# Expert stage: the tile table is stored and loaded from SyncE's queue, and the down weights are asked for after it

## The chip, the cores and the metric

One core of one Trainium2 chip runs the whole program in one launch. The metric is the device time of that launch in microseconds; the number quoted for a kernel is the median of several runs. The kernel before takes 2543.39 us (three runs: 2538.61, 2543.39 and 2545.72 us).

## The reference

Eight sequences of 256 tokens, 256 wide, pass through four pairs of a mixer and a feed-forward part, each followed by a residual and a layer norm. The change lies in the feed-forward part of the second pair, a mixture of 32 large and 16 small experts of which every token takes its best four (two neighbouring large experts share a small one):

```python
def _routing(x2d, gate_w):
    logits = x2d @ gate_w.T
    rw = softmax(logits); scores = sigmoid(logits)
    _, sel = top_k(scores, 4)
    w = take_along_axis(rw, sel, axis=-1)
    return w / w.sum(axis=-1, keepdims=True), sel

def _moe(x2d, Wg, Wu, Wd, cw):
    g = einsum('th,ehi->eti', x2d, Wg)
    u = einsum('th,ehi->eti', x2d, Wu)
    a = silu(g) * u * cw.T[:, :, None]
    return einsum('eti,eih->th', a, Wd)

large = _moe(x, Wg, Wu, Wd, cw_large)        # 32 experts, 96 wide
small = _moe(x, cWg, cWu, cWd, cw_small)     # 16 experts, 128 wide
out = large + 0.05 * small
x = layernorm(x + out)
```

## The kernel before

The program is a row of stages, each written as one instruction stream per engine, with a barrier of all engines between two stages. Waits are on semaphores that the program sets by hand; nothing reorders the streams, so the order in the code is the order on each engine and on each engine's DMA queue.

The expert stage (`l1_ffn`) does not multiply every token with every expert. During the attention stage before it, the four chosen experts of each token are found and GpSimd scatters a token's row to a place in `moe_x_rows` in DRAM, one indirect DMA per 128 rows and choice (`scatter`, L1331, issued at L1337). The last 12 of these 64 scatters are issued at the head of the expert stage, four before and eight after the routing of the last sequence is known. Each counts up `rows_out`.

At the head of the stage VectorE finishes the routing of the last sequence and works out a table with one row per tile of 128 gathered tokens (95 tiles): the first row to read, the large expert, the small expert. The table is `tabi`, 128 x 4 integers, one tile per partition, and its end is `tab_ready` (L1642). To be read by the sequencers, it has to lie in one partition, so it goes through DRAM: it is stored to `tab_dram` (the profile calls it `moe_tiles`), and loaded twice, as `rowi` (read by SyncE) and `rowp` (read by TensorE). In the kernel before, ScalarE's stream does this:

```python
act.wait_ge(tab_ready, 1)
nc.scalar.dma_start(tab_dram, tabi[:, :]).then_inc(tab_stored, 16)
act.wait_ge(tab_stored, 16)
for dst in (rowi, rowp):
    nc.scalar.dma_start(dst[:, :], tab_dram....).then_inc(tab_loaded, 16)
act.wait_ge(sub_ready, 1)
nc.scalar.activation(ex[:, :, :], ex[:, :, :], ACT.Exp).then_inc(ex_ready, 1)
```

The last two lines are a link of another chain, the combine weights: VectorE subtracts the row maxima from all logits (L1644, L1645, `sub_ready`), ScalarE takes the exponentials (L1577, `ex_ready`), and VectorE goes on with the weights `wk` and the places `back` where each token finds its results (L1649 to L1677). Only behind all of that stands VectorE's part of the first tile.

SyncE's stream in the stage begins with the load of the large experts' down weights `dL` (L1439, 3 MB in 96 rows of 32 KB), then waits for `tab_loaded` and `rows_out`, and then, per tile, reads the first row from `rowi` (L1446), asks for the tile's 128 rows `xl` (L1447, six tiles ahead), and stores the results (L1451).

Per tile TensorE transposes the rows (`turn_tile`, L1503), multiplies with the gate and up weights of the tile's experts (`gate_up`, L1520 and L1523), transposes the activations (`turn_a`, L1534) and multiplies with the down weights (`down`, L1547 for `dL`, L1548 for the small expert). ScalarE copies the transposed rows and takes the silu (L1580, L1589, L1590), VectorE makes the product `a` (L1720, L1721) and copies its transpose (L1729). TensorE's order is `gate_up(t)`, `turn_tile(t+2)`, `turn_a(t-1)`, `down(t-2)`. The first `down` waits for `down_loaded`. Beside tiles 8 to 73 VectorE also quantizes weights of a later stage, which GpSimd loads into `routes_raw` (L1476) from the moment that `back` is done.

Of the kernel before, what the change touches and what calls it, by code (L numbers as in the profile page):

```python
# [1356 lines left out]
def l1_ffn(nc, sh, w):  # L1357


    _, E, EI = w["L1_ffn_Wg"].shape  # L1360
    _, SE, SI = w["L1_ffn_cWg"].shape
    SMALL_SCALE = 0.05
    TT = ITEMS * NT
# [5 lines left out]
    with ExitStack() as ctx:  # L1369
# [35 lines left out]
        tabi = ph.sb("tabi", [P, 4], I32)  # L1405
        rowi = ph.sb("rowi", [1, P * 4], I32)
        rowp = ph.sb("rowp", [1, P * 4], I32)
# [3 lines left out]
        a = [ph.sb(f"a{n}", [P, 2, P]) for n in range(2)]  # L1411
# [17 lines left out]
        tab_dram = nc.dram_tensor("moe_tiles", (P, 4), I32).ap()  # L1429
# [6 lines left out]

        @block.sync
        def _(sp):
            sp.dma_start(dL[:, :, :], w["L1_ffn_Wd"]).then_inc(down_loaded, 16)  # L1439
            sp.wait_ge(tab_loaded, 32)  # L1440
            sp.wait_ge(routes.rows_out, 16 * TT * TOPK)
            for t in range(TILES + XL):
                if t < TILES:
                    if t >= XL:
                        sp.wait_ge(xt_turned, t - XL + 1)
                    r = sp.value_load(rowi[0:1, 4 * t:4 * t + 1], min_val=0, max_val=E * ROOM)  # L1446
                    sp.dma_start(xl[t % XL][:, :], x_rows[bass.ds(r, P), :]).then_inc(x_in[t % XL], 16)  # L1447
                if t >= XL:
                    q = t - XL
                    sp.wait_ge(y_kept, q + 1)  # L1450
                    sp.dma_start(y_rows[q * P:(q + 1) * P, :], yo[q % YO][:, :]).then_inc(rows_back[q % YO], 16)  # L1451
            for n in range(YO):
                sp.wait_ge(rows_back[n], 16 * len(range(n, TILES, YO)))
# [114 lines left out]
        @block.scalar  # L1568
        def _(act):
            routing.keep(act, 0, 0)  # L1570
            act.wait_ge(tab_ready, 1)
            nc.scalar.dma_start(tab_dram, tabi[:, :]).then_inc(tab_stored, 16)
            act.wait_ge(tab_stored, 16)
            for dst in (rowi, rowp):
                nc.scalar.dma_start(dst[:, :], tab_dram.rearrange("t c -> (t c)").rearrange("(a n) -> a n", a=1)).then_inc(tab_loaded, 16)
            act.wait_ge(sub_ready, 1)
            nc.scalar.activation(ex[:, :, :], ex[:, :, :], ACT.Exp).then_inc(ex_ready, 1)  # L1577
            def keep_tile(t):
                act.wait_ge(xt_turned, t + 1)
                nc.scalar.copy(xt[t % 2][:, :, :].rearrange("p k t -> p (k t)"), XT[t % 2][:, 0:KC * P]).then_inc(xt_kept, 1)  # L1580

            keep_tile(0)
            keep_tile(1)
            for t in range(TILES + 2):
                if t < TILES:
                    act.wait_ge(gu_ready, t + 1)
                    if t >= 2:
                        act.wait_ge(a_ready, t - 1)
                    nc.scalar.activation(s[t % 2][:, 0:EI], GU[t % 2][:, 0:EI], ACT.Silu)  # L1589
                    nc.scalar.activation(s[t % 2][:, EI:EI + SI], GU[t % 2][:, 2 * EI:2 * EI + SI], ACT.Silu).then_inc(silu_ready, 1)  # L1590
                if t + 2 < TILES:
                    keep_tile(t + 2)
                if t >= 2:
                    q = t - 2
                    act.wait_ge(down_ready, q + 1)
                    if q >= YO:
                        act.wait_ge(rows_back[q % YO], 16 * (q // YO))
                    nc.scalar.copy(yo[q % YO][:, :], YP[q % 2][:, 0:D]).then_inc(y_kept, 1)
# [2338 lines left out]
```

## Time and profile before

| what | value |
|---|---|
| median of three runs | 2543.39 us |
| lowest and highest run | 2538.61 and 2545.72 us |
| the profiled execution's own time | 2540.14 us |
| span of its profile | 2538.4 us |
| mean granted TensorE clock | 0.936 of full speed |
| TensorE busy (matmul) | 2207.6 us, 87% |
| VectorE busy | 1672.1 us, 66% |
| ScalarE busy | 1449.6 us, 57% |
| GpSimd busy | 864.6 us, 34% |

Times in the trace are microseconds from the start of the span. The expert stage is the stretch from 894.7 to about 1202 us. A timeline row gives the start, the length, the engine, the source line, the operation with what it writes and reads, how many instructions were merged, and in brackets how long the engine had been idle and what ended that. `SPq` and `ACTq` are DMA issues and other sequencer work of SyncE and ScalarE. A tile is called by its number: `gate_up(0)` is that of tile 0.

### The profile page before, as it was taken

What the parts mean: (1) busy time and instruction counts of PE and PEld (TensorE: products, weight loads), DVE (VectorE), ACT (ScalarE), POOL (GpSimd) and SP (SyncE); (2) the same over time, 40 slices, a digit from 0 to 9 for tenths busy, and PEclk for the clock granted to TensorE, in tenths of its full rate; (3) what the DMA queues carried; (4) which work ended last, traced back from release to release, by engine and by line L of the source; (5) the groups of instructions that cost most, each with busy time, mean ns of one, the idle gap of its engine ahead of it and who ended that gap; (6) DMA issues with size and microseconds to landing.
All of it is one profiled execution on the core that took longest, in us unless ns stands there. A gap on an engine that the chain in (4) does not pass through costs nothing. (4 is left out here: it accounts for less than half of the span.)

```text
span 2538.4 us, 47638 instructions
## 1 busy us (share of the span) xinstructions
PE 2207.6 (87%) x16423; PEld 1931.7 (76%) x16423; DVE 1672.1 (66%) x4005; ACT 1449.6 (57%) x3812; POOL 864.6 (34%) x887
## 2 busy tenths in 40 slices
PE   6887979999999849999478988899696899996997
PEld 5776868999999839998256766677685576765997
DVE  5785868888888745552488887778364555554554
ACT  5775547777777613333477676776242666563442
POOL 3321110011111220000678787768486243422000
PEclk8998989999999969999689999999798999997999
DMA  4000110000000653332411111000400000000001
GB/s 150 1 1 17 49 53 18 2 18 18 18 18 18 207 141 115 119 103 88 135 41 49 51 51 47 34 34 1 119 1 1 1 1 1 1 1 1 1 1 34
DMA packets 74223, 111.77 MB, mean 44 GB/s; under 512 B 16026, under 2 KB 59666, under 8 KB 72868
## 3 DMA queue, kind: packets, MB, share of 16 engines
q1 hardware_dynamic: 66352, 87.22, 10.7%
q0 software_dynamic: 7488, 21.50, 2.6%
q8 instruction: 136, 2.23, 0.4%
q14 instruction: 99, 0.81, 0.1%
q10 hardware_dynamic: 148, 0.01, 0.0%
HBM read 79.73 MB, written 28.97 MB: 43 GB/s over the span
## 5 line engine op out<-in xcount | busy, mean ns | idle before, releaser
L1921 POOL TENSOR_TENSOR l2a_hb<-l2a_hb,l2a_Cb 128x1024 f32<-128x1024 f32 x128 | 303.1, 2379 | 117.3 <-DVE l2a_hb L2402 116.5
L2402 DVE TENSOR_TENSOR_SCAN l2a_hb<-l2a_dA,l2a_dB 128x1024 f32<-128x1024 f32 x128 | 289.2, 2275 | 72.0 <-PE l2a_dB L2008 27.4
L2243 ACT ACTIVATE l2a_dA<-l2a_delta,l2a_An 128x255 f32<-128x255 f32 x512 | 214.5, 498 | 26.3 <-DVE l2a_delta L2331 13.8
L2008 PE MATMUL l2a_dB<-l2a_diag,l2a_dxT 64*128 64x128 f32 x2048 | 187.8, 305 | 26.1 <-DVE l2a_hb L2402 13.3
L2008 PEld LDWEIGHTS l2a_dB<-l2a_diag,l2a_dxT 64*128 64x128 f32 x2048 | 138.9, 193 | 89.3 <-PE l2a_dB L2008 37.1
L964 PE MATMUL l1a_QK<-l1a_xh,early_wqkv_h 128*128 128x256 f32 x512 | 146.6, 286 | 1.5 <-DVE l1a_xl L128 1.5
L964 PE MATMUL l1a_QK<-l1a_xh,early_wqkv 128*128 128x256 f32 x512 | 144.1, 281 | 0.0
L964 PE MATMUL l1a_QK<-l1a_xl,early_wqkv_h 128*128 128x256 f32 x512 | 143.9, 281 | 0.0
L2028 PE MATMUL l2a_YS<-ident,l2a_hb 128*128 128x128 f32 x1024 | 140.4, 283 | 1.0 <-POOL l2a_hb L1921 1.0
L1223 ACT ACTIVATE l1a_ex<-l1a_S,l1a_nm 128x256 f32<-128x256 f32 x256 | 119.3, 471 | 36.7 <-DVE l1a_nm L1275 36.7
L2028 PEld LDWEIGHTS l2a_YS<-ident,l2a_hb 128*128 128x128 f32 x1024 | 115.1, 144 | 12.1 <-POOL l2a_hb L1921 1.2
L1720 DVE TENSOR_TENSOR l1f_a<-l1f_s,l1f_GU 128x96 f32<-128x96 f32 x95 | 24.1, 254 | 140.0 <-ACT l1f_s L1590 140.0
L1258 DVE TENSOR_TENSOR l1a_qkl<-l1a_QK,l1a_qkh 128x512 fp32r<-128x512 f32 x128 | 87.9, 687 | 38.9 <-ACT l1a_qkh L1198 37.4
L3086 ACT COPY l3a_eT<-l3a_PT 128x512 f32<-128x512 f32 x96 | 56.8, 591 | 91.3 <-PE l3a_PT L2969 91.3
L3220 DVE TENSOR_REDUCE l3a_mx<-l3a_S 128x2 f32<-128x512 f32 (+1 forms) x96 | 65.6, 683 | 62.1 <-PE l3a_S L2923 62.1
L1337 POOL DMA_INDIRECT moe_x_rows<-X,routes_idx x64 | 63.7, 996 | 116.9 <-PE l1a_QK L964 86.9
L3077 ACT ACTIVATE l3a_ex<-l3a_S,l3a_nm 128x128 f32<-128x128 f32 (+1 forms) x256 | 90.6, 435 | 21.7 <-DVE l3a_nm L3223 21.6
L1523 PE MATMUL l1f_GU<-routes_over_high,l1f_xt 128*128 x380 | 99.7, 386 | 0.0
L964 PEld LDWEIGHTS l1a_QK<-l1a_xh,early_wqkv_h 128*128 128x128 f32 x512 | 97.3, 190 | 1.9 <-issue 1.9
L964 PEld LDWEIGHTS l1a_QK<-l1a_xl,early_wqkv_h 128*128 128x128 f32 x512 | 97.6, 191 | 0.0
L964 PEld LDWEIGHTS l1a_QK<-l1a_xh,early_wqkv 128*128 128x128 f32 x512 | 97.2, 190 | 0.0
L1215 ACT ACTIVATE l1a_pr<-l1a_ex,l1a_rz 128x256 f32<-128x256 f32 x128 | 65.2, 510 | 50.5 <-DVE l1a_rz L1266 47.6
(734 smaller groups left out, 7703.7 us busy)
## 6 DMA issues: line engine op xcount, KB each, us to landing
l2a_Cb<-c_rows SPq DMA_DIRECT2D x8, 2048.0 KB, 7.5
l1f_xl<-moe_x_rows SPq DMA_DIRECT2D x95, 128.0 KB, 2.0
moe_y_rows<-l1f_yo SPq DMA_DIRECT2D x95, 128.0 KB, 1.7
first_raw<-in_L_attn_w_qkv_dram SPq DMA_DIRECT2D x18, 256.0 KB, 2.8
moe_x_rows<-X SPq DMA_DIRECT2D x1, 4224.0 KB, 17.2
l1f_dL<-in_L_ffn_Wd_dram SPq DMA_DIRECT2D x1, 3072.0 KB, 16.9
X<-in_L_attn_x_dram SPq DMA_DIRECT2D x8, 256.0 KB, 6.0
routes_raw<-in_L_attn_w_o_dram SPq DMA_DIRECT2D x4, 512.0 KB, 4.2
```

Source lines behind the costliest of these rows:

```text
L964: ins = pe.matmul(out, a, b, start=(first and n == 0), stop=(last and n == len(passes) - 1), **more)
L1215: nc.scalar.activation(pr0[:, h % 2, :], ex[:, h % 2, 0, :], ACT.Copy, scale=rz[:, h % 2, 0:1]).then_inc(probs_ready, 1)
L1223: last = nc.scalar.activation(ex[:, h % 2, j, :], S[h % 2][:, j * SEQ:(j + 1) * SEQ], ACT.Exp, bias=nm[:, h % 2, j:j + 1], scale=SCALE, ac ...
L1258: nc.vector.tensor_tensor(qkl[:, h % 2].rearrange("p n t -> p (n t)"), QK[h % 2][:, :], qkh[:, h % 2].rearrange("p n t -> p (n t)").bitcas ...
L1523: last = nc.tensor.matmul(GU[t % 2][:, 2 * EI:2 * (EI + SI)], xt[t % 2][:, kc, :], wS[:, kc, :, bass.ds(small, 1), :], start=(kc == 0), st ...
L1921: nc.gpsimd.tensor_tensor(h[:, :, :], h[:, :, :], Cb[p][:, s0:s0 + UN, :], ALU.mult).then_inc(hc_ready, 1)
L2008: last = nc.tensor.matmul(out[:, m:m + 2, j * P + a:j * P + a + HP], dxT[q][a:a + HP, j, c * P:(c + 1) * P], diag[q][a:a + HP, j, s0 + m:s ...
L2028: last = nc.tensor.matmul(YS[j][:, c * P:(c + 1) * P], hb[u % RING][:, n, j * P:(j + 1) * P], sh.ident[:, :], is_transpose=True, start=Fal ...
L2243: last = nc.scalar.activation(dA[(i * NU + u) % DAS][:, n, 1:SEQ], delta[q][:, c, 1:SEQ], ACT.Exp, scale=An[:, c, s0 + n:s0 + n + 1])
L2402: nc.vector.tensor_tensor_scan(flat(hb[u % RING]), flat(dA[(i * NU + u) % DAS]), dB[u % 2][:, :], 0.0, ALU.mult, ALU.add).then_inc(scanned, 1)
L3077: last = nc.scalar.activation(ex[:, b % NB, cols], S[b % 3][:, cols], ACT.Exp, bias=nm[:, b % NB, n:n + 1])
L3220: nc.vector.tensor_reduce(mx[:, b % NB, 0:nh], S[b % 3][:, :].rearrange("p (h k) -> p h k", h=nh), AX_X, ALU.max).then_inc(max_ready, 1)
```

## The change

The wait for the table, its store, the wait for the store and the two loads leave ScalarE's stream and stand at the head of SyncE's stream in this stage. The load of the down weights, which stood there first, comes behind them. No instruction is added or taken away, and no semaphore changes.

```diff
         @block.sync
         def _(sp):
+            sp.wait_ge(tab_ready, 1)
+            sp.dma_start(tab_dram, tabi[:, :]).then_inc(tab_stored, 16)
+            sp.wait_ge(tab_stored, 16)
+            for dst in (rowi, rowp):
+                sp.dma_start(dst[:, :], tab_dram.rearrange("t c -> (t c)").rearrange("(a n) -> a n", a=1)).then_inc(tab_loaded, 16)
             sp.dma_start(dL[:, :, :], w["L1_ffn_Wd"]).then_inc(down_loaded, 16)
             sp.wait_ge(tab_loaded, 32)
             sp.wait_ge(routes.rows_out, 16 * TT * TOPK)
...
         def _(act):
             routing.keep(act, 0, 0)
-            act.wait_ge(tab_ready, 1)
-            nc.scalar.dma_start(tab_dram, tabi[:, :]).then_inc(tab_stored, 16)
-            act.wait_ge(tab_stored, 16)
-            for dst in (rowi, rowp):
-                nc.scalar.dma_start(dst[:, :], tab_dram.rearrange("t c -> (t c)").rearrange("(a n) -> a n", a=1)).then_inc(tab_loaded, 16)
             act.wait_ge(sub_ready, 1)
             nc.scalar.activation(ex[:, :, :], ex[:, :, :], ACT.Exp).then_inc(ex_ready, 1)
```

SyncE at the head of the expert stage, before (in front the source line; `l1f_` marks names of this stage):

```order
L1437 UNCONDITIONAL_BRANCH
L1439 DMA l1f_dL<-in_L_ffn_Wd_dram 96x8192
L1446 TENSOR_LOAD l1f_rowi
L1446 ISA x2
L1447 ISA
L1447 DMA l1f_xl<-moe_x_rows 128x256
```

and with the change, whose lines are five further down from there on:

```order
L1437 UNCONDITIONAL_BRANCH
L1440 DMA moe_tiles<-l1f_tabi 128x4
L1443 DMA l1f_rowi<-moe_tiles 1x512
L1443 DMA l1f_rowp<-moe_tiles 1x512
L1444 DMA l1f_dL<-in_L_ffn_Wd_dram 96x8192
L1451 TENSOR_LOAD l1f_rowi
L1451 ISA x2
L1452 ISA
L1452 DMA l1f_xl<-moe_x_rows 128x256
```

The load of `dL` moves from the first place on SyncE's queue to the fourth, directly ahead of the row loads `xl`.

ScalarE at the same place, before:

```order
L3775 COPY l1f_xT<-l1f_AT 128x512
L1572 DMA moe_tiles<-l1f_tabi 128x4
L1575 DMA l1f_rowi<-moe_tiles 1x512
L1575 DMA l1f_rowp<-moe_tiles 1x512
L1577 ACTIVATE l1f_ex<-l1f_ex 128x512
L1580 COPY l1f_xt<-l1f_T 128x256
```

and with the change:

```order
L3775 COPY l1f_xT<-l1f_AT 128x512
L1577 ACTIVATE l1f_ex<-l1f_ex 128x512
L1580 COPY l1f_xt<-l1f_T 128x256
L1580 COPY l1f_xt<-l1f_Y 128x256
```

The exponentials of the combine weights now stand directly behind the copy of the routing, with no DMA and no wait for one between.

## Rows read from the trace of the kernel before

**Rows 1.** Timeline of ScalarE: the table's store, its first load, the exponentials.
```profile
906.52 0.35 ACTq L1572 DMA_DIRECT2D moe_tiles<-l1f_tabi  x1
915.19 0.48 ACTq L1575 DMA_DIRECT2D l1f_rowi<-moe_tiles  x1
...
915.97 0.63 ACT L1577 ACTIVATE l1f_ex<-l1f_ex 128x512 f32<-128x512 f32 x1 [19.52 <-DMA moe_tiles<-l1f_tabi]
```

**Rows 2.** Timeline of VectorE: before and after its wait for the exponentials, and tile 0.
```profile
907.12 0.69 DVE L1645 TENSOR_TENSOR l1f_ex<-routes_raw,l1f_nm 128x512 f32<-128x512 f32 x1
916.63 0.20 DVE L1649 TENSOR_SCALAR l1f_spot<-routes_idx 128x64 f32<-128x64 uint32 x1 [8.82 <-ACT l1f_ex L1577]
...
934.72 0.25 DVE L1720 TENSOR_TENSOR l1f_a<-l1f_s,l1f_GU 128x96 f32<-128x96 f32 x1
```

**Rows 3.** Timeline of SyncE: its first issue of the stage, and the row loads.
```profile
894.69 0.35 SPq L1439 DMA_DIRECT2D l1f_dL<-in_L_ffn_Wd_dram  x1
918.15 7.03 SPq L1447 DMA_DIRECT2D l1f_xl<-moe_x_rows  x7
```

**Rows 4.** Source line 1441, SyncE's wait for the scatters: length in ns, first and last start.
```profile
L1441 SPq EVENT_SEMAPHORE  x1: 17/17/17, 916.2 to 916.2; - x1
```

**Rows 5.** Source line 1446 up to 920 us, SyncE reading the table.
```profile
L1446 SPq TENSOR_LOAD <-l1f_rowi x3: 276/281/476, 917.2 to 919.7; - x3
```

**Rows 6.** Timeline of TensorE over the first tiles.
```profile
920.23 0.66 PE L1503 MATMUL l1f_T<-ident,l1f_xl 128*128 128x128 f32 x2 [19.13 <-DMA l1f_xl<-moe_x_rows]
...
929.18 0.38 PE L1503 MATMUL l1f_Y<-ident,l1f_xl 128*128 128x128 f32 x2
935.22 0.69 PE L1534 MATMUL l1f_AT<-ident,l1f_a 128*128 128x128 f32 x2 [5.66 <-DVE l1f_a L1721]
...
940.12 0.81 PE L1520 MATMUL l1f_GU<-routes_over_low,l1f_xt 128*128 x4
...
942.94 0.81 PE L1520 MATMUL l1f_GU<-routes_over_low,l1f_xt 128*128 x4
```

**Rows 7.** DMA issues: engine, count, KB each, median us from issue to landing.
```profile
l1f_xl<-moe_x_rows SPq DMA_DIRECT2D x95, 128.0 KB, 2.0
...
l1f_dL<-in_L_ffn_Wd_dram SPq DMA_DIRECT2D x1, 3072.0 KB, 16.9
...
routes_raw<-in_L_attn_w_o_dram SPq DMA_DIRECT2D x4, 512.0 KB, 4.2
...
routes_over_high<-in_L_ffn_cWd_dram SPq DMA_DIRECT2D x4, 512.0 KB, 8.1
...
c_rows<-l2a_bc SPq DMA_DIRECT2D x8, 16.0 KB, 1.5
...
moe_tiles<-l1f_tabi ACTq DMA_DIRECT2D x1, 2.0 KB, 8.6
```

**Rows 8.** DMA queues from 898.3 to 902.3 us: packets, MB, share of 16 engines; then issues.
```profile
q1 hardware_dynamic: 19, 0.62, 70.6%
q0 software_dynamic: 1, 0.00, 0.5%
...
moe_x_rows<-X,routes_idx POOLq DMA_INDIRECT x3
```

**Rows 9.** DMA queues from 902.3 to 908.3 us.
```profile
q1 hardware_dynamic: 47, 1.54, 107.8%
q0 software_dynamic: 39, 0.13, 9.9%
```

**Rows 10.** Timeline of GpSimd: the last two scatters, and the first loads for the quantizer.
```profile
910.23 0.96 POOL L1337 DMA_INDIRECT moe_x_rows<-X,routes_idx  x1 [0.30 <-issue]
911.49 0.96 POOL L1337 DMA_INDIRECT moe_x_rows<-X,routes_idx  x1 [0.30 <-issue]
...
935.10 1.64 POOL L1476 DMA_DIRECT2D routes_raw<-in_L_ffn_w_gate_up_dram  x2 [22.07 <-DVE moe_back L1677]
```

**Rows 11.** Windows of 1 us: busy time per engine, granted TensorE clock, DMA share, GB/s.
```profile
933.00:934.00 1.00, 0.00 (x0) 0.00 (x0) 1.00 (x12) 0.00 (x0) 0.00 (x0) 0.50 0.00 0
```

## Prediction

> **What bounds the kernel now.** The page's chain of waits covers only the last stage, so I read the head of the expert stage engine by engine. First ScalarE's timeline [rows 1]: the table's store is issued at 906.52, the moment the table is ready, lands 8.6 us later [rows 7], and only then do the two loads and the exponentials follow; these end at 916.6. Then VectorE [rows 2]: it has done its subtraction by 907.81, sits idle for 8.82 us because the exponentials stand behind that store, and comes to tile 0 only at 934.72. Then SyncE [rows 3 to 5]: `dL` goes out at 894.69; the scatters are in at 916.2, the table is there at 917.2, and the first rows are asked for at 918.15. Then TensorE [rows 6]: rows come at 920.23, the work that needs no VectorE ends at 929.18 + 0.38 = 929.56, and it waits 5.66 us for VectorE's product until 935.22. From `gate_up(3)` at 940.12 on, tiles follow every 942.94 - 940.12 = 2.82 us without a gap, so whatever moves `gate_up(3)` moves the end of the stage, and the stages behind it, by as much.
>
> So two chains meet in tile 0, and **VectorE's is the last by 5.66 us**. The reader should see that the change helps this chain surely, and ask what it does to the other one, the rows.
>
> **The change, part by part.** *The exponentials* no longer wait for a DMA. ScalarE takes them when VectorE's subtraction ends: 907.81 + 0.63 [rows 1] is about 908.5 instead of 916.6, so VectorE is 8.1 us earlier and reaches tile 0 at 934.72 - 8.1 = 926.6. Nothing on ScalarE stands behind the removed waits except this and the copies of tile 0, which wait for TensorE anyway.
>
> *The store* goes out from SyncE at about 906.5, since SyncE has nothing else to do. Its landing is bounded by 1.5 us (a small store to DRAM, c_rows) and the 8.6 us of now. I take 2.0, near the lower end: in the trace of before the store ran beside the 3 MB of `dL`, which now isn't asked for yet; only scatters are under way. The store is in at 908.5, the two loads go out (0.48 us for the first [rows 1]), and take 2.0 us as now (915.19 to 917.2 [rows 1, 5]): the table is there at 910.5, 6.7 us earlier.
>
> *The down weights* pay for it. They go out behind the loads at about 909.3 instead of 894.69, and with 16.9 us [rows 7] land at 926.2 instead of 911.6. TensorE's first use of them lies between `turn_a(0)` at 935.22 and `gate_up(3)` at 940.12 [rows 6], so `down(0)` itself doesn't wait. But two others do.
>
> First, the **row loads stand behind `dL` on the same queue**. That a transfer waits there for those ahead shows in the small down weights: 512 KB behind other loads take 8.1 us, another 512 KB load 4.2 us [rows 7]. So rows asked for at any time before 926.2 land at 926.7 or so at the earliest (the half us is an estimate, a fraction of the 2.0 us that 128 KB take by themselves).
>
> Second, **the scatters**. In the trace `dL` holds them back: from 898.3 to 902.3 queue 1 moved 19 packets and the scatters' queue 0 a single one, though three scatters were issued in that time [rows 8]; in the 6 us after that it was 47 to 39 [rows 9]. Now `dL` starts as the last scatters are issued, the last one at 911.49 to 912.45 [rows 10], with one more at 910.23, 1.26 us ahead of it. Those two meet `dL` as the first two did before, and the wait for `rows_out`, over at 916.2 now [rows 4], lasts until between about 923 and 927.2 (at worst 1 us behind the end of `dL`, an estimate: a backlog of most of the 12 scatters took 4.6 us, from `dL`'s landing at 911.6 to 916.2). From there it is 0.95 us to the issue (917.2 to 918.15) and 2.08 us to TensorE's start (918.15 to 920.23): 930.2 at the latest.
>
> The Trainium skill, "DMA: Bandwidth & Descriptors", section "Queues, rings and completion order", says that each DMA engine takes turns between its queues packet by packet. The second window agrees, with 47 to 39; the first, with 19 to 1, doesn't. By that rule the two scatters would be through before `dL` ends, rows would come at 926.7, and the sum below would be -1.0 us instead of +0.8.
>
> So TensorE's first transpose, call it T, is not at 920.23 but between 926.7 and 930.2; **I take 928.5**, the middle, since either of the two reasons alone is enough for most of it.
>
> *What TensorE then does.* From T it works through as now, 929.56 - 920.23 = 9.33 us, to `turn_a(0)`. VectorE was ready at 926.6, so there is no 5.66 us gap. Closing the gap also keeps the clock: in the gap the granted clock fell to 0.50, that is 1.2 GHz [rows 11], and TensorE took 940.12 - 935.22 = 4.90 us from `turn_a(0)` to `gate_up(3)`, which at the pace of later tiles are 2.82 + 0.22 = 3.04 (0.22 for `turn_a`, an estimate from transposes at full clock). So `gate_up(3)` comes at T + 12.4, and the change breaks even at T = 940.12 - 12.4 = 927.7. With T = 928.5 the sum is **+0.8 us**; with the ends of T, -1.0 and +2.5.
>
> *GpSimd's first loads* of 1 MB for the quantizer follow VectorE's chain and go out near 926.9 instead of 935.10 [rows 10], into the row loads. I cost this at nothing, since tile 1's rows are needed after tile 0's and each later tile has some 3 us; if the cover fails, it is up to 1.5 us, an estimate: rows that take 2.0 us by themselves would take up to twice that, less some half us of slack.
>
> **The sum**: the profiled execution took 2540.14 us, so it would be 2540.9; it lies 3.25 below the median of the runs, and against the median, 2543.4, the forecast is **2544.2 us**. About 0.3%, 7.6 us, is what a measurement can tell from no change here; the gain on VectorE's chain (8.1 us) would just show, but is given back by the rows.
>
> **The rivals.** *A: the row loads and scatters are not held up by `dL`.* Then rows come about 917.5 (last scatter issued by 912.45, some 2 us to land, 3.0 to T), TensorE is through with its first part at 926.9, and VectorE's 926.6 plus 0.5 for the product gives `turn_a(0)` at 927.1 and `gate_up(3)` at 930.1: -10.0 us, 2533.4. For it: small row loads need few packets. Against it: rows 8, and the 8.1 us in rows 7. 6%.
>
> *B, slower: the store is no quicker from SyncE.* If the scatters and not `dL` made the store take 8.6 us, the table comes at 917.2 as now, `dL` goes out at about 915.9 and lands at 932.8, rows behind it at 933.3, `gate_up(3)` at 945.7: +5.6, and +6.8 with the quantizer's 1 MB, which would then fall into `dL` itself: 2550.2. It is above the 0.3% only when the store takes some 10 us. For it: scatters are issued up to 912.45, and the store landed when their backlog was nearly drained. Against it: scatters alone ask for 128 KB every 1.26 us, and other small transfers land in 1.5 to 2.0. 6%. The Trainium skill, same page, section "Issuing engines are not separate DMA queues", says that all issuing engines' DMAs run on the same 16 engines, and moving an issue saves its issue time alone; by that, the new queue would leave the store at 8.6 us, which is this rival. No row tests the queue apart from its place in time.
>
> *C: `rows_out` is held up more than I allow*, three scatters instead of two, and the quantizer's loads fall into the rows: T near 931 and 1.5 us more, +4.8: 2548.2. 18%.
>
> **How the numbers follow.** The forecast's own case has 70%, C 18%, A 6%, B 6%. Faster by over 0.3% is A and a little of unforeseen: 0.07. Slower by over 0.3% is half of B and the tail of C: 0.06. The rest, 0.87, is within 0.3%. The range takes in the forecast's -1.0 to +2.5, C and B above, and below half of the spread of the runs: 2538.0 to 2550.5; A is left out.
>
> **What would show it.** Exponentials at about 907.9 and no wait of VectorE there; the store's landing near 2 us, `dL`'s issue near 909; SyncE's wait for `rows_out` ending at 923 or later; TensorE's first transpose between 926.7 and 930.2, its wait then for rows and not for VectorE; no fall of the granted clock between the first tiles. I am wrong if rows come before 924, or the store takes over 5 us, or `gate_up(3)` is more than 4 us away from 940.

## The result, and the profile after

Over 22 runs of each, the changed kernel takes 2545.34 us and the kernel before 2541.43 us, medians that lie closer together than the runs of one kernel do (2535.16 to 2549.39 us for the kernel before). The ratio is **1.0015, with a 95% interval of 1.0008 to 1.0022**: the change costs 2.0 to 5.6 us, about 3.8. That is inside the 0.3% that were called no change, on the slow side, and inside the range of the prediction. The median of the kernel before is 2 us lower than that of the three runs that the forecast started from (2543.39 us). The profiled execution of the changed kernel took 2548.04 us, with a span of 2546.3 us.

SyncE's timeline in the changed kernel, where [rows 3] showed the down weights first:

```profile
906.20 0.34 SPq L1440 DMA_DIRECT2D moe_tiles<-l1f_tabi  x1
907.63 0.32 SPq L1443 DMA_DIRECT2D l1f_rowi<-moe_tiles  x1
...
908.27 0.33 SPq L1444 DMA_DIRECT2D l1f_dL<-in_L_ffn_Wd_dram  x1
926.92 7.07 SPq L1452 DMA_DIRECT2D l1f_xl<-moe_x_rows  x7
```

The store is issued when the table is ready, the loads follow 1.43 us later instead of 8.67 [rows 1], and the down weights go out at 908.27. But the first rows are asked for at 926.92, where it was 918.15. What SyncE waited for in between is line 1446, the scatters (same columns as [rows 4]):

```profile
L1446 SPq EVENT_SEMAPHORE  x1: 17/17/17, 925.9 to 925.9; - x1
```

The DMA issues from 903 to 912 us, with KB and median us to landing, show eight of these scatters, half of which land within 4 us:

```profile
l1f_dL<-in_L_ffn_Wd_dram SPq DMA_DIRECT2D x1, 3072.0 KB, 17.2
moe_x_rows<-X,routes_idx POOLq DMA_INDIRECT x8, 4.0
moe_tiles<-l1f_tabi SPq DMA_DIRECT2D x1, 2.0 KB, 1.4
```

The same view from 908.3 to 912.5 us counts only the last four, under way beside the down weights, and they took 14.5 us (median). The prediction had counted on two:

```profile
moe_x_rows<-X,routes_idx POOLq DMA_INDIRECT x4, 14.5
```

ScalarE, then VectorE, in the changed kernel, which answer to [rows 1, 2]:

```profile
907.53 0.63 ACT L1577 ACTIVATE l1f_ex<-l1f_ex 128x512 f32<-128x512 f32 x1 [11.39 <-DVE l1f_ex L1645]
```

```profile
908.19 0.19 DVE L1649 TENSOR_SCALAR l1f_spot<-routes_idx 128x64 f32<-128x64 uint32 x1 [0.70 <-ACT l1f_ex L1577]
...
926.17 0.20 DVE L1677 TENSOR_SCALAR moe_back<-l1f_top 128x64 uint32<-128x64 f32 x1
938.87 0.26 DVE L1720 TENSOR_TENSOR l1f_a<-l1f_s,l1f_GU 128x96 f32<-128x96 f32 x1 [12.51 <-ACT l1f_s L1590]
```

VectorE's wait for the exponentials is 0.70 us instead of 8.82, its chain ends at 926.37, and then it is idle for 12.51 us: the roles are exchanged, the rows are now the last. TensorE shows it, beside [rows 6]:

```profile
929.86 0.66 PE L1508 MATMUL l1f_T<-ident,l1f_xl 128*128 128x128 f32 x2 [29.08 <-DMA l1f_xl<-moe_x_rows]
933.31 0.69 PE L1508 MATMUL l1f_Y<-ident,l1f_xl 128*128 128x128 f32 x2 [2.79 <-DMA l1f_xl<-moe_x_rows]
...
941.03 0.38 PE L1539 MATMUL l1f_AT<-ident,l1f_a 128*128 128x128 f32 x2
...
944.07 0.81 PE L1525 MATMUL l1f_GU<-routes_over_low,l1f_xt 128*128 x4
```

The first transpose is 9.6 us later than in the kernel before, and there is a second wait, 2.79 us for tile 1's rows, whose load is the slowest of the seven with 5.2 us (2.0 in [rows 7]). `gate_up(3)` starts at 944.07 instead of 940.12. The table was ready 0.32 us earlier in this execution (906.20, 906.52), so the head of the stage takes 4.27 us longer, and that is the size of the loss. The last `down` of the stage with `dL` starts at 1204.5 where it was 1200.6, later by as much once the 0.32 us are added.

### The profile page after: what moved, and what is told of

The parts are those of the page before. It is cut to its first block and busy times, and to the rows that moved or that the text cites. A ratio compares the mean times of both kernels' runs of the same rounds, so it can differ in the third digit from the quotient of the medians.

```text
span 2546.3 us, 47638 instructions
## 1 busy us (share of the span) xinstructions
PE 2207.1 (87%) x16423; PEld 1931.0 (76%) x16423; DVE 1671.5 (66%) x4005; ACT 1449.7 (57%) x3812; POOL 865.8 (34%) x887
## 3 DMA queue, kind: packets, MB, share of 16 engines
q1 hardware_dynamic: 66500, 87.23, 10.8%
## 5 line engine op out<-in xcount | busy, mean ns | idle before, releaser
L1258 DVE TENSOR_TENSOR l1a_qkl<-l1a_QK,l1a_qkh 128x512 fp32r<-128x512 f32 x128 | 88.0, 687 | 37.5 <-ACT l1a_qkh L1198 35.8
```

What stands on the lines that cost most here:

```text
L1258: nc.vector.tensor_tensor(qkl[:, h % 2].rearrange("p n t -> p (n t)"), QK[h % 2][:, :], qkh[:, h % 2].rearrange("p n t -> p (n t)").bitcas ...
```

## The experiments

All times in the table are microseconds after the table was ready, which is the moment of the store's issue (for `e2_exp_first`, where the store comes behind the exponentials, it is the end of VectorE's last instruction on the table, line 1642: 904.72 + 0.15). "Scatters in" is the end of SyncE's wait for them; where the trace has no row for it, the next thing that SyncE does stands in its place, the first read of the table at 928.4 us in `e5_order_only` and the issue of the down weights in `e8_rows_then_down`. All rows are of one profiled execution each; "tile 1" is how far the second tile's transposes start behind the first's. The ratio is that of timed runs (12 of each experiment, 5 of `e7_first_split`) to runs of the kernel before on the same chip.

| kernel | scatters in | first transpose | tile 1 | gate_up(3) | against before | ratio (95%) |
|---|---|---|---|---|---|---|
| before | 9.7 | 13.7 | +1.1 | 33.6 | | |
| the change | 19.7 | 23.7 | +3.5 | 37.9 | +4.3 | 1.0015 (1.0008 to 1.0022) |
| e1_down_first | 9.2 | 13.3 | +1.0 | 24.1 | -9.6 | 0.9965 (0.9952 to 0.9978) |
| e2_exp_first | 10.8 | 15.3 | +1.0 | 26.8 | -6.8 | 0.9971 (0.9957 to 0.9984) |
| e3_raw_late | 19.6 | 23.1 | +0.8 | 33.9 | +0.3 | 0.9990 (0.9978 to 1.0002) |
| e4_down_on_act | 19.8 | 23.9 | +3.4 | 37.5 | +3.9 | 1.0003 (0.9991 to 1.0016) |
| e5_order_only | 21 | 26.7 | +1.7 | 39.7 | +6.1 | 1.0033 (1.0021 to 1.0045) |
| e6_split_late | 15.8 | 19.0 | +1.1 | 30.3 | -3.3 | 0.9981 (0.9971 to 0.9990) |
| e7_first_split | 8.4 | 11.6 | +1.0 | 24.0 | -9.6 | 0.9956 (0.9943 to 0.9969) |
| e8_rows_then_down | 8.4 | 25.9 | +0.5 | 36.6 | +3.0 | 1.0020 (1.0010 to 1.0030) |

0.001 of the ratio is 2.5 us. The theory: two chains meet in tile 0, VectorE's and that of the rows; taking the table out of ScalarE's way helps the first, and the new place of the down weights costs the second more than was to be had.

**e1_down_first: only the order undone.** The table stays on SyncE's queue, the down weights are asked for first.

```diff
+            sp.dma_start(dL[:, :, :], w["L1_ffn_Wd"]).then_inc(down_loaded, 16)
             sp.wait_ge(tab_ready, 1)
...
-            sp.dma_start(dL[:, :, :], w["L1_ffn_Wd"]).then_inc(down_loaded, 16)
```

> The change with one part undone: the table stays on SyncE's queue, but the down weights are asked for first again, ahead of the wait for the table. Theory (the down weights' new place holds up scatters and rows; the queue that the table is on matters little): the store lands only behind the 3 MB, at 912 to 916, the table is read at about 917, the first transpose starts at 920 to 921 as in the kernel before, and since the exponentials no longer wait, gate_up(3) starts at about 932.6 instead of 940.1: -7 to -8 us against the kernel before, ratio 0.997. Rival (taking the table to SyncE's queue is itself what costs): ratio 1.001 to 1.002 as with the whole change.

SyncE's timeline, then TensorE's:

```profile
907.75 0.35 SPq L1441 DMA_DIRECT2D moe_tiles<-l1f_tabi  x1
915.96 0.30 SPq L1444 DMA_DIRECT2D l1f_rowi<-moe_tiles  x1
```

```profile
921.02 0.66 PE L1508 MATMUL l1f_T<-ident,l1f_xl 128*128 128x128 f32 x2 [18.69 <-DMA l1f_xl<-moe_x_rows]
...
928.67 0.38 PE L1539 MATMUL l1f_AT<-ident,l1f_a 128*128 128x128 f32 x2
...
931.80 0.81 PE L1525 MATMUL l1f_GU<-routes_over_low,l1f_xt 128*128 x4
```

Beside the 3 MB the store takes 8.2 us again, now on SyncE's queue, the rows come as early as in the kernel before, and nothing waits for VectorE: -9.6 us in the trace, 0.9965 in the runs. The queue costs nothing; the order does. It is more than the expected 7 to 8 mainly because TensorE needs 10.8 us from its first transpose to `gate_up(3)` (921.02 to 931.80) and not the 12.4 of the prediction: it works on with no wait longer than 1.04 us, and its granted clock goes from 0.50 (1.2 GHz) to 1.00 (2.4 GHz) while it does, between 926 and 927 us (windows with the columns of [rows 11]):

```profile
926.00:927.00 1.00, 1.00 (x6) 0.82 (x5) 0.96 (x12) 0.08 (x1) 0.00 (x0) 0.71 0.39 107
927.00:928.00 1.00, 1.00 (x7) 0.97 (x7) 0.96 (x11) 0.60 (x3) 0.00 (x0) 1.00 0.08 27
```

**e2_exp_first: the kernel before, with the exponentials moved ahead of the table in ScalarE's stream.** Both queues and the order on SyncE are as they were.

```diff
+            act.wait_ge(sub_ready, 1)
+            nc.scalar.activation(ex[:, :, :], ex[:, :, :], ACT.Exp).then_inc(ex_ready, 1)
             act.wait_ge(tab_ready, 1)
...
-            act.wait_ge(sub_ready, 1)
-            nc.scalar.activation(ex[:, :, :], ex[:, :, :], ACT.Exp).then_inc(ex_ready, 1)
```

> The kernel before, with only the exponentials moved ahead of the wait for the table in ScalarE's stream; both DMA queues as before, down weights first. Theory (VectorE's chain was the last of the two, by 5.66 us): the store is issued about 2 us later but lands at 915 as before, rows at 920 to 921, VectorE done with its chain at about 926.6; gate_up(3) at about 932.6, -7 to -8 us, ratio 0.997. Rival (VectorE's wait is covered by something else that comes as late): no change, ratio 1.000.

The store goes out 1.4 us after the table is ready and is in at 915.05, and VectorE's wait is gone (0.70 us). ScalarE's timeline:

```profile
906.24 0.35 ACTq L1574 DMA_DIRECT2D moe_tiles<-l1f_tabi  x1
915.05 0.48 ACTq L1577 DMA_DIRECT2D l1f_rowi<-moe_tiles  x1
```

-6.8 us in the trace, a little less than the expected 7 to 8, and 0.9971 in the runs, an interval that overlaps with that of `e1_down_first`: most of the gain is there without any change of queue. TensorE's first transpose is now the later of the two chains, 2.0 us behind that of `e1_down_first`, as the store went out 1.4 us later and took 0.6 us more.

The store's 8.8 us here (906.24 to 915.05) end well behind the down weights, which went out at 893.07, took 16.8 us and were in at 909.9. In the kernel before, too, these are in at 894.69 + 16.9 = 911.6 [rows 3, 7] and the store 3.5 us later. Its queue (q10) had moved no packet up to 910 us; from 911.4 to 914 it moved 136 of its 148, beside the scatters (q0) that had piled up behind the down weights:

```profile
q0 software_dynamic: 277, 0.76, 107.2%
q10 hardware_dynamic: 136, 0.00, 3.0%
```

So the store seems to be held up twice, by the down weights themselves and by the scatters that they leave behind; the two were not tried apart.

**e3_raw_late: the change, with the quantizer's first loads held back.**

```diff
             pool.wait_ge(back_ready, 1)
+            pool.wait_ge(xt_turned, 6)
             load_raw(0)
```

> The whole change, with the quantizer's first loads on GpSimd held back until six tiles have been transposed. Theory (they delay tile 1's rows): the second tile's rows come about 1.1 us behind the first's as in the kernel before, instead of 3.45 us; gate_up(3) some 2.3 us earlier than with the change, ratio to the kernel before 1.0006 (1.000 to 1.001). Rival (the rows of tile 1 are late because the down weights' queue has not drained): gap still 3 us or more, ratio 1.0015.

TensorE's timeline; the table was ready at 909.00 here:

```profile
932.11 0.66 PE L1509 MATMUL l1f_T<-ident,l1f_xl 128*128 128x128 f32 x2 [28.54 <-DMA l1f_xl<-moe_x_rows]
932.87 0.69 PE L1509 MATMUL l1f_Y<-ident,l1f_xl 128*128 128x128 f32 x2
```

Tile 1 follows 0.76 us behind tile 0 instead of 3.45, and tile 0 itself is 0.5 us earlier, counted from the table. `gate_up(3)` gains 4.0 us against the whole change, more than the expected 2.3, and nearly all of its loss: +0.3 us is left. Of the 4.0 us, 2.7 are tile 1's and 0.5 tile 0's. The other 0.8 lie between tile 1's transposes and `gate_up(3)`, 10.0 us here (932.87 to 942.85) and 10.8 in the changed kernel (933.31 to 944.07), and there the clock differs: the changed kernel, with the idle 2.79 us after its first transposes, has 0.50 until 940 us, and this one 1.00 from 938 on (windows of the changed kernel, then of this one):

```profile
939.00:940.00 1.00, 1.00 (x5) 1.00 (x4) 0.33 (x2) 0.22 (x1) 0.00 (x0) 0.50 0.00 0
940.00:941.00 1.00, 1.00 (x7) 0.85 (x6) 0.00 (x0) 0.00 (x0) 0.00 (x0) 1.00 0.00 0
```

```profile
936.00:938.00 2.00, 2.00 (x7) 1.53 (x7) 0.00 (x0) 0.01 (x1) 0.00 (x0) 0.51 0.45 130
938.00:940.00 2.00, 2.00 (x14) 1.85 (x13) 0.45 (x2) 0.88 (x5) 0.00 (x0) 1.00 0.01 2
```

The runs agree (0.9990, with 1 in the interval, which doesn't touch that of the whole change). So the collision of GpSimd's 1 MB with the rows is what turned a draw into a loss. GpSimd's timeline in the changed kernel, and its DMA issues from 926 to 936 us, show the two side by side, the row loads landing in 2.9 us (median) where [rows 7] has 2.0:

```profile
926.66 1.63 POOL L1481 DMA_DIRECT2D routes_raw<-in_L_ffn_w_gate_up_dram  x2 [12.95 <-DVE moe_back L1677]
```

```profile
routes_raw<-in_L_ffn_w_gate_up_dram POOLq DMA_DIRECT2D x2, 512.0 KB, 5.1
l1f_xl<-moe_x_rows SPq DMA_DIRECT2D x7, 128.0 KB, 2.9
```

**e4_down_on_act: the change, with the down weights on ScalarE's queue**, behind the exponentials, so that the row loads have a queue without them.

```diff
-            sp.dma_start(dL[:, :, :], w["L1_ffn_Wd"]).then_inc(down_loaded, 16)
...
             nc.scalar.activation(ex[:, :, :], ex[:, :, :], ACT.Exp).then_inc(ex_ready, 1)
+            nc.scalar.dma_start(dL[:, :, :], w["L1_ffn_Wd"]).then_inc(down_loaded, 16)
```

> The whole change, with the down weights asked for on ScalarE's queue behind the exponentials (about 908), so that the row loads no longer stand behind them on one queue. Theory A (the scatters, held up by the 32 KB packets, are what is late): SyncE's wait for the scatters still ends at about 925.5, first transpose at about 930, ratio 1.001 to 1.002. Theory B (the row loads wait for the down weights on their own queue): rows come by 920, gate_up(3) near 932, ratio 0.997.

```profile
L1445 SPq EVENT_SEMAPHORE  x1: 17/17/17, 924.8 to 924.8; - x1
```

The source line of SyncE's wait for the scatters ends at 924.8, 19.8 us after the table was ready (904.98), as in the whole change (19.7), and the first transpose is as late. Theory A holds: the scatters decide. About the queue of the row loads the run says nothing, as they are asked for at 925.88, when the down weights have landed (906.31 + 17.7 = 924.0). The trace has +3.9 us; the runs, 0.9991 to 1.0016, can't tell that from no change.

**e8_rows_then_down: the change, with the wait for the scatters ahead of the down weights.** This takes the scatters out of the down weights' way and leaves the row loads behind them.

```diff
+            sp.wait_ge(routes.rows_out, 16 * TT * TOPK)
             sp.dma_start(dL[:, :, :], w["L1_ffn_Wd"]).then_inc(down_loaded, 16)
             sp.wait_ge(tab_loaded, 32)
-            sp.wait_ge(routes.rows_out, 16 * TT * TOPK)
```

> The whole change, with SyncE's wait for the scatters moved ahead of the issue of the down weights: these go out only once the scatters are in, directly ahead of the row loads. Theory (row loads stand behind the down weights on the same queue): the wait for the scatters ends at 914 to 916, the down weights land 15 to 17 us later, and the first transpose comes no earlier than that, 930 to 933; gate_up(3) 4 to 8 us later than in the kernel before, ratio 1.0015 to 1.003. Rival (row loads slip between the rows of the down weights): first transpose at 918 to 922, VectorE is the last, gate_up(3) near 931, ratio 0.9965.

SyncE's timeline, the landing of the down weights (us, the last number), and TensorE's timeline:

```profile
915.54 0.33 SPq L1445 DMA_DIRECT2D l1f_dL<-in_L_ffn_Wd_dram  x1
916.90 17.84 SPq L1452 DMA_DIRECT2D l1f_xl<-moe_x_rows  x7
```

```profile
l1f_dL<-in_L_ffn_Wd_dram SPq DMA_DIRECT2D x1, 3072.0 KB, 17.1
```

```profile
932.99 0.66 PE L1508 MATMUL l1f_T<-ident,l1f_xl 128*128 128x128 f32 x2 [31.27 <-DMA l1f_xl<-moe_x_rows]
```

Undisturbed, the scatters are in 8.4 us after the table. The rows are asked for at 916.90, the down weights land at 915.54 + 17.1 = 932.6, and the first transpose starts at 932.99, 0.4 us behind that: the row loads wait for the 3 MB ahead of them. That it is the shared queue that makes them wait isn't shown: in the changed kernel the scatters, on another queue, were held up nearly as long (14.5 us), and no run has the row loads beside the down weights on a queue of their own. `gate_up(3)` is 3.0 us later than in the kernel before, a little less than expected, as tile 1's rows come with tile 0's (+0.5). Each of the two hold-ups is enough by itself.

**e5_order_only: the table on ScalarE's queue, only the down weights moved**, behind SyncE's wait for the loaded table.

```diff
-            sp.dma_start(dL[:, :, :], w["L1_ffn_Wd"]).then_inc(down_loaded, 16)
             sp.wait_ge(tab_loaded, 32)
+            sp.dma_start(dL[:, :, :], w["L1_ffn_Wd"]).then_inc(down_loaded, 16)
             sp.wait_ge(routes.rows_out, 16 * TT * TOPK)
```

> The other half of the change alone: the table stays on ScalarE's queue with the exponentials behind it, and only the down weights go to the later place, behind SyncE's wait for the loaded table. Theory (the place of the down weights decides, not the queue): the store from ScalarE's queue also lands in 1.0 to 1.5 us now, the down weights go out some 1.3 us later than in the whole change, SyncE's wait for the scatters ends about 17 to 18 us after that, gate_up(3) 4 to 6 us later than in the kernel before; ratio 1.002. Rival (SyncE's queue is what makes the store quick): the store takes 5 us or more from ScalarE's queue and the ratio is 1.003 or above.

ScalarE's timeline:

```profile
907.42 0.35 ACTq L1572 DMA_DIRECT2D moe_tiles<-l1f_tabi  x1
908.86 0.48 ACTq L1575 DMA_DIRECT2D l1f_rowi<-moe_tiles  x1
```

From ScalarE's queue, too, the store is in after 1.44 us when no down weights are ahead of it. They go out 2.6 us later than in the whole change, twice what was expected, since SyncE now waits for the table's landing and not for the store's; the rest follows: +6.1 us, just above the 4 to 6 expected. The ratio, 1.0033, lies where the rival had it; what rules the rival out is the store's 1.44 us. The 8.6 us of before were the down weights' doing, not the queue's.

**e6_split_late and e7_first_split: rows of 8 KB instead of 32 KB.** The down weights are asked for in four pieces, once at the place of the change, once first (otherwise as in `e1_down_first`).

```diff
-            sp.dma_start(dL[:, :, :], w["L1_ffn_Wd"]).then_inc(down_loaded, 16)
+            for e in range(0, E, 8):
+                sp.dma_start(dL[:, e:e + 8, :], w["L1_ffn_Wd"][:, e:e + 8, :]).then_inc(down_loaded, 16)
...
-                    pe.wait_ge(down_loaded, 16)
+                    pe.wait_ge(down_loaded, 16 * 4)
```

> The whole change, with the down weights asked for in four pieces of eight experts, so that a row is 8 KB in place of 32 KB; same bytes, same place on the queue. Theory A (the length of a packet is what holds the scatters back, one turn each): SyncE's wait for the scatters ends by 917 to 920, row loads then only stand behind the rest of the down weights, first transpose at 917 to 925, gate_up(3) 2 to 8 us earlier than in the kernel before, ratio 0.997 to 0.999. Theory B (the amount of bytes ahead is what counts): the wait still ends at about 925, ratio 1.0015.

> The down weights first again and the table on SyncE's queue, as in the first experiment, but in four pieces of 8 KB rows. Theory (two chains now end together: rows at 13.3 us after the store's issue, VectorE ready at 20.7 us after it): rows come earlier than in the first experiment, by 1 to 4 us, but VectorE is the last, so gate_up(3) gains no more than 0.5 us; ratio to the kernel before 0.996 to 0.9975. Rival (rows are still the last): -2 us or more beyond the first experiment, ratio 0.9955 or below.

SyncE's wait for the scatters in `e6_split_late`, where the table was ready at 910.03, ends at 925.8:

```profile
L1447 SPq EVENT_SEMAPHORE  x1: 17/17/17, 925.8 to 925.8; - x1
```

That is 15.8 us after the table, 3.9 us sooner than with 32 KB rows and 7.4 us later than undisturbed (8.4 in `e8_rows_then_down`): between the two theories, so the length of the rows is probably a part of it and the bytes ahead another (the edit also makes four loads of one, which wasn't tried apart). It makes the change's order a gain (0.9981). In `e7_first_split` the store takes 5.5 us instead of 8.2 (SyncE's timeline), and VectorE comes to tile 0 without a pause:

```profile
907.50 0.35 SPq L1442 DMA_DIRECT2D moe_tiles<-l1f_tabi  x1
913.05 0.28 SPq L1445 DMA_DIRECT2D l1f_rowi<-moe_tiles  x1
```

```profile
919.14 0.66 PE L1509 MATMUL l1f_T<-ident,l1f_xl 128*128 128x128 f32 x2 [17.07 <-DMA l1f_xl<-moe_x_rows]
...
928.08 0.44 PE L1540 MATMUL l1f_AT<-ident,l1f_a 128*128 128x128 f32 x2
```

```profile
927.58 0.24 DVE L1721 TENSOR_TENSOR l1f_a<-l1f_s,l1f_GU 128x96 f32<-128x96 f32 x1
```

The rows are 1.6 us earlier than in `e1_down_first`, and `gate_up(3)` gains nothing by it (24.0 against 24.1). VectorE starts the product at 927.58, straight behind its chain, and TensorE waits for it, but only 0.3 us. About 1.0 us had gone before: from the first transposes to the last ones ahead of `turn_a(0)` it took 8.4 us (919.14 to 927.58) against 7.4 (921.02 to 928.45), as TensorE's granted clock left 0.50 between 926 and 927 us in both, and the earlier start only meant a longer run at the low clock. The last 0.3 went between `turn_a(0)` and `gate_up(3)`. So that VectorE was the last, as expected, is a small part of why nothing was gained. The intervals of the two ratios overlap. Both versions beat the kernel before and the change.

## Why the prediction came out as it did

**VectorE's chain: right.** Expected at 926.6, its end was 926.37; the exponentials came at 907.53. `e2_exp_first` shows that this alone is worth 6.8 us.

**The store: right, and quicker than taken.** 1.4 us instead of 2.0. Rival B, that the store would be no quicker, fell: `e1_down_first` has it at 8.2 us on SyncE's queue behind the down weights, `e5_order_only` at 1.4 on ScalarE's without them. Its ground, that the store landed only when the backlog of scatters was nearly drained, was true of the kernel before; but it was the down weights that had made the backlog. The section "Issuing engines are not separate DMA queues" of the Trainium skill's page "DMA: Bandwidth & Descriptors" says that DMAs run on the same 16 engines whichever engine issues them. The runs agree with it in these numbers: the issuing engine made no difference, the order did. What I drew from it for the rival, that the store would stay slow, didn't follow, since the order had changed too.

**The rows: right in kind, at the end of the range in size.** The down weights landed at 925.5 (expected 926.2), the scatters were in at 925.9 (923 to 927.2), the first transpose was at 929.86 (926.7 to 930.2, taken 928.5). Of the two reasons given, the scatters were the one that decided (`e4_down_on_act`); that row loads land only behind the down weights ahead of them was true as well and came second (`e8_rows_then_down`), but that their shared queue is the reason isn't shown. Rival A, that nothing is held up, fell by both. By packets taking turns the first transpose would have been at 926.7; the changed kernel's queues from 910 to 917 us show 50 packets of the down weights' queue to 14 of the scatters':

```profile
q1 hardware_dynamic: 50, 1.51, 95.9%
q0 software_dynamic: 14, 0.05, 3.4%
```

So the window of 19 packets to 1 [rows 8] was the better guide than that of 47 to 39. It says even more than the prediction read from it: the three issues listed include one that starts at 902.09, at the window's end, but four scatters had gone out from 895.38 to 900.22, and up to 902.3 one packet had moved. Rows of a quarter of the length brought the scatters 3.9 of the 11.3 us back towards undisturbed. Why the scatters don't get a turn after each long packet isn't settled.

**The quantizer's loads: the step that failed.** "I cost this at nothing, since tile 1's rows are needed after tile 0's and each later tile has some 3 us." The cover was counted from tile 2 on; tile 1's rows are needed 1.1 us behind tile 0's, and came 3.45 us behind. The bound of 1.5 us was too small as well: `e3_raw_late` shows 4.0 us for it, of which 0.8 lie where the clock rises later. Rival C had these loads fall into the rows, and its +4.8 us is near what came; but its other half, scatters held up for longer than allowed, did not happen (925.9), and its price for the loads was the same 1.5 us. GpSimd's loads were put in the way by the very gain on VectorE's chain, whose end releases them: at 926.66, within 0.3 us of the first row load.

**The sum.** Expected +0.8 us; the trace has +4.3 and the runs +3.8 (2.0 to 5.6). Three terms were off. Without the quantizer's loads, in `e3_raw_late`, the first transpose came at the equivalent of 929.6 (23.1 after 906.52), 1.1 us behind the 928.5 taken. From there to `gate_up(3)` it took 10.7 us (942.85 - 932.11) instead of 12.4, 1.7 less: the 3.04 us behind `turn_a(0)` were exact (939.81 to 942.85), but the 9.33 before it were 7.7, mainly as the clock rose earlier within the first tiles than in the kernel before. And the quantizer's loads cost 4.0 us instead of nothing. 0.8 + 1.1 - 1.7 + 4.0 is 4.2, the 4.3 but for rounding. That the forecast came as near as this is partly luck, since one error took back part of the others; the 1.1 us between 2544.2 and 2545.34 are luck too, as the kernel before had meanwhile come out 2 us lower. One of the prediction's own signs of being wrong did appear: `gate_up(3)`, at 944.07, is a little more than 4 us away from 940. That the clock would not fall between the first tiles was right: it was at 0.50 up to 940 us and at 1.00 from there.

## What to carry to other kernels

When a change frees one of two chains that meet, price what it does to the other one, and then what the freed chain releases: here an engine that was done 8 us sooner sent 1 MB into the very loads that had become the last. Before a large load is moved, look for the small transfers that it will meet: here its own lateness cost nothing, as its first use was far off, but a store and scatters that met it took 8 to 15 us instead of 1.4 to 4, on three different queues. If only one instruction stands behind a slow wait, move that instruction ahead of it before moving the wait elsewhere.

## What the runs showed of the hardware that was not expected

A 2 KB store beside a 3 MB load took 8.2 to 8.8 us, and 1.4 us without it, on either queue; with the load's rows at 8 KB instead of 32 KB it took 5.5 us.

The stage after the expert stage, which no edit touched, varies from one profile to the next. TensorE's products in it (line 2008) start between 1265.6 and 1779.3 us in the kernel before and between 1269.8 and 1788.0 in the changed one, which is 513.7 and 518.2 us. Of the experiments, the first, third, sixth, seventh and eighth have 513 to 515 us, the second, fourth and fifth 518. In the windows of its first 75 us the granted clock is 0.91 in the kernel before and 0.86 in the changed one (the two profiles in this order; the columns are those of [rows 11]):

```profile
1265.00:1340.00 75.00, 61.41 (x468) 46.30 (x470) 62.47 (x57) 56.02 (x128) 50.31 (x28) 0.91 0.10 36
```

```profile
1269.00:1344.00 75.00, 59.26 (x428) 43.92 (x428) 57.97 (x51) 54.71 (x125) 49.83 (x28) 0.86 0.10 36
```

What the head of the expert stage leaves of the 7.9 us between the two profiled spans, some 4 us, comes from here, so each edit is better judged at the head of its own stage. What sets this was not tried, and one profile of each kernel can't tell whether an edit has a share in it.
